# Gated transformer kernel: gates folded into weights, biases as products of ones, normalisation on ScalarE with a shift from GpSimd, expert picks on GpSimd, new orders

### What does this kernel compute?

```
x = x + tanh(g_xattn[0]) * L0_xattn(layernorm(x), ctx)       # 4 heads of 64, out @ Wo.T + bo
x = x + tanh(g_ffn[0])   * L0_ffn(layernorm(x))              # x @ (W + lora).T + b
x = x + tanh(g_xattn[1]) * L1_xattn(layernorm(x), ctx, ctx)  # one head of 256, biases on q, k, v
x = x + tanh(g_ffn[1])   * L1_ffn(layernorm(x))              # 16 heads of 16 over x itself, plus 8 experts, top 2 of a softmax gate
```

### Which lines change?

- The gates leave the loop. `tanh(g)` is multiplied once into Wo, into W plus lora, into the value weights of the third block and the value columns of the last one, and into the bias rows (POOL, first batch only). DVE's `gate_scales`, `gr1` and the gating of `rec2` go; the residual sums take a constant, or `rr1`, and a plain base.
- The biases bo and b are added by one more product in `project_o` and `ffn0`: `ones16` times a packed row (`b_o`, `b_f`). The third block's value bias sits in the row of `wv1` that the ones column of the context meets. POOL's three base sums go, and with them `xg`, `x1g`, `x2g`. x is loaded a second time into `x0` for the first residual sum (`load_x0`).
- `normalise` moves from DVE to ACT as `Identity(scale * x + bias)`; the bias is `-mean * rstd`, a third step of POOL's `rstd`.
- `gate_pick`, `gate_combine` (the sum of the picks), `gate_weights` and `gate_scaled` move from DVE to POOL; the reciprocal stays on DVE as `gate_recip`.
- Steps are cut in two where they waited on themselves (`norm0_sums` and `norm0`, `norm2_sums` and `norm2`, `max2` per half, `q2_lower` and `k2_lower`, `combine_copy` and `combine_lo`).
- The order of every engine is new, and the boundary of the iteration is moved: `project_vg`, `values0` and `query_keys` end PE's body. A sixth stage f holds DVE's `norm2`, POOL's `finish` and SP's `store`.
- POOL's clearing of the padded probabilities covers the padding alone.

```diff
-STAGES = 5
+STAGES = 6
...
             def project_o(b):
...
-                    oT_hi[:, c, :], oT_lo[:, c, :], lin_hi[:, WO, c, :], lin_lo[:, WO, c, :])]).then_inc(wo_s.sem, 1)
+                    oT_hi[:, c, :], oT_lo[:, c, :], lin_hi[:, WO, c, :], lin_lo[:, WO, c, :])] + [(ones16, b_o)]).then_inc(wo_s.sem, 1)
...
-                    h[:, c, :], l[:, c, :], lin_hi[:, WF, c, :], lin_lo[:, WF, c, :])]).then_inc(f0_s.sem, 1)
+                    h[:, c, :], l[:, c, :], lin_hi[:, WF, c, :], lin_lo[:, WF, c, :])] + [(ones16, b_f)]).then_inc(f0_s.sem, 1)
...
+            def normalise(n, src, b):
+                act.wait_ge(ln[n].sem, ln[n].after("shift", b))
+                if past(b - 1):
+                    act.wait_ge(xTs[n].sem, xTs[n].after("ps", b - 1))
+                act.activation(xn[n][:], src[:], ACT.Identity, bias=ln_sh[n][:], scale=ln_rs[n][:]).then_inc(ln[n].sem, 1)
...
-            def residual(ch, step, b, dst, bank, gate, base, base_s, frees):
...
-                stt(dst[:], bank[0:LQ, 0:D], gate, base[:], ALU.mult, ALU.add).then_inc(ch.sem, 1)
+            def residual(ch, step, b, dst, bank, base, free, fstep, lnn):
...
+                stt(dst[:], bank[0:LQ, 0:D], rr1[:] if ch is o1_s else 1 / (SX * SW), base[:], ALU.mult, ALU.add).then_inc(ch.sem, 1)
...
+                pool.wait_ge(ln[n].sem, ln[n].after("rstd", b))
+                pool.nop(nofuse=True)
+                pool.tensor_scalar(ln_sh[n][:], ln_mv[n][:, 0:1], ln_rs[n][:], -1.0, ALU.mult, ALU.mult).then_inc(ln[n].sem, 1)
...
+            def gate_wo(a):
+                if first(a):
+                    pool.wait_ge(linear_in, 2 * DMA)
+                    pool.wait_ge(gates_s.sem, gates_s.after("tanh", 0))
+                    pool.tensor_scalar(lin[:, WO], lin[:, WO], th[:, 0:1], None, ALU.mult).then_inc(gated_s.sem, 1)
...
+            def gate_pick(d):
+                pool.wait_ge(gate_s.sem, gate_s.after("indexf", d))
...
+                pool.tensor_scalar(pick0[:], iota, topf[:, 0:1], top[:, 0:1], ALU.is_equal, ALU.mult).then_inc(gate_s.sem, 1)
+                pool.tensor_scalar(pick1[:], iota, topf[:, 1:2], top[:, 1:2], ALU.is_equal, ALU.mult).then_inc(gate_s.sem, 1)
...
+            def gate_weights(d):
+                pool.wait_ge(gate_s.sem, gate_s.after("comb", d))
+                pool.wait_ge(rs_s.sem, rs_s.after("recip", d))
```

More of the change, by code:

```diff
@@ L173, in flamingo_kernel @@
         filled = sem("filled")
-        gates_s = chain("gates_s", "tanh scales rows")
+        gates_s = chain("gates_s", "tanh")
+        gated_s = chain("gated_s", "wo b_lin wf wv wvg b_vg")
+        blin_s = chain("blin_s", "scaled half packed")
         lora_s = chain("lora_s", "ps1 t1 ps2 t2 ps added")
@@ L190, in flamingo_kernel @@
         vps = chain("vps", "ps hi lo")
-        ln = [chain(f"ln{n}", "stats mean_var var_eps rstd xn") for n in range(4)]
+        ln = [chain(f"ln{n}", "stats mean_var var_eps rstd shift xn") for n in range(4)]
         xTs = [chain(f"xT{n}s", "ps hi lo") for n in range(4)]
-        xg_s, x1g_s, x2g_s, acc_s = (chain(n, "sum") for n in ("xg_s", "x1g_s", "x2g_s", "acc_s"))
+        acc_s = chain("acc_s", "sum")
         qs = chain("qs", "ps hi lo")
@@ L1186, in body @@
+                if DD: mean_var(3, d)
                 if EE: probs2_lo(0, e)
                 if EE: probs2_lo(1, e)
[L1188 to L1195 removed]
@@ L1196, in body @@
-                if DD: wex_lo_half(3, d)
-                if EE: norm2(e)
-                if C: normalise(2, x2, c)
-                if B: probs0_lo(0, b)
-                if DD: xT_lo(3, d, bankD, moe[NG - 1], "ps")
-                if C: xT_lo(2, c, bankC, qps, "ps")
-                if B: probs0_lo(1, b)
-                if A: keys_lo(a)
-                if A: stats(0, xin, x_in, "x", a)
-                if DD: v2_lower(d)
-                if A: mean_var(0, a)
-                if DD: gate_negmax(d)
@@ L1220, in _ @@
+                if DD: wex_lo_half(1, d)
+                if A: ctxT_lo(0, a)
+                if B: A_lower(b)
+                if DD: bias_experts(d)
+                if A: bias_lin(a)
             iterations(dve, body)
@@ L1260, in ctxT_hi, with gate_scaled @@
+            def gate_scaled(d):
+                pool.wait_ge(gate_s.sem, gate_s.after("bias", d))
+                if past(d - 1):
+                    pool.wait_ge(moe[NG - 1].sem, moe[NG - 1].after("odd", d - 1))
+                pool.nop(nofuse=True)
+                pool.tensor_scalar(cgS[:], cgb[:, 0:E], 1 / (SX * SW), None, ALU.mult).then_inc(gate_s.sem, 1)
             def ctxT_hi(a):
```

437 lines of the change are left out of this document (230 added, 207 removed).

### What does the profiler show before the change?

One profiled execution on the slowest core, in us unless ns is written; L12 is line 12 of the kernel. 1 busy time (PEld: TensorE's weight loads), 2 busy tenths in 40 slices (PEclk: granted clock), 3 DMA queues, 4 the chain that ended last, 5 costly groups with the idle time before them and its releaser, 6 DMA issues. The chain is left out here.

```text
span 962.1 us, 34570 instructions
## 1 busy us (share of the span) xinstructions
PE 842.9 (88%) x11700; PEld 663.7 (69%) x11700; DVE 821.5 (85%) x1979; ACT 562.4 (58%) x1230; POOL 505.0 (52%) x692
## 2 busy tenths in 40 slices
PE   5578898999999999999999999999999999998875
PEld 2457776777777767777776777777677777776653
DVE  4678899888989988898998888999988898999664
ACT  2444666655666666656666665666665566666443
POOL 4122665454566555556665555566545456655443
PEclk9787999999999999999999999999999999999998
DMA  8211122121112221111122121112212111211100
GB/s 302 67 56 46 51 69 68 51 67 53 44 56 65 67 64 55 60 49 53 58 67 67 51 66 51 48 53 67 67 51 67 54 44 56 65 51 48 37 6 11
DMA packets 37298, 58.49 MB, mean 61 GB/s; under 512 B 5644, under 2 KB 23938, under 8 KB 37140
## 3 DMA queue, kind: packets, MB, share of 16 engines
q1 hardware_dynamic: 37268, 58.10, 18.9%
HBM read 34.44 MB, written 3.67 MB: 40 GB/s over the span
## 5 line engine op out<-in xcount | busy, mean ns | idle before, releaser
L1275 POOL TENSOR_TENSOR acc<-part,acc 112x256 f32<-112x256 f32 x256 | 269.9, 1054 | 38.9 <-DVE acc L1150 20.2
L1246 POOL TENSOR_SCALAR ln_ve<-ln_mv 112x1 f32<-112x1 f32 x128 | 32.4, 253 | 203.5 <-DVE ln_mv L963 203.5
L813 ACT ACTIVATE part<-bankE,cgS 112x256 f32<-112x256 f32 x256 | 107.7, 476 | 32.9 <-DVE cgS L1113 22.5
L1258 POOL TENSOR_TENSOR xg<-xin,gbrow 112x256 f32<-112x256 f32 x32 | 25.2, 787 | 187.3 <-DVE x L1022 187.3
L323 PE MATMUL bankE<-wexs_hi,xT_hi 128*112 128x512 f16 x256 | 99.9, 390 | 16.3 <-ACT part L813 16.3
L1058 DVE TENSOR_TENSOR p_lo<-p2T,p_hi 112x896 f16<-112x896 f32 x64 | 95.2, 1526 | 9.4 <-ACT p_hi L804 9.4
L323 PE MATMUL bankE<-wexs_hi,xT_lo 128*112 128x512 f16 x256 | 96.9, 379 | 0.0
L323 PE MATMUL bankE<-wexs_lo,xT_hi 128*112 128x512 f16 x256 | 96.9, 379 | 0.0
L1250 POOL TENSOR_TENSOR ln_rs<-ln_ve,cst 112x1 f32<-112x1 f32 x128 | 72.8, 569 | 10.7
L796 ACT ACTIVATE p2T<-quad 112x896 f32<-112x896 f32 x64 | 55.3, 915 | 22.2 <-PE quad L571 22.2
L1120 DVE TENSOR_REDUCE mx<-quad 112x8 f32<-112x896 f32 x64 | 66.8, 1086 | 1.2 <-issue 0.2
(11 more groups left out here) (237 smaller groups left out, 3341.3 us busy)
## 6 DMA issues: line engine op xcount, KB each, us to landing
ctf<-in_ctx_T SPq DMA_DIRECT2D x32, 375.0 KB, 3.0
ctn<-in_ctx_n SPq DMA_DIRECT2D x32, 375.0 KB
kvB<-kvA SPq DMA_DIRECT2D x32, 281.2 KB, 2.4
kc<-kvB SPq DMA_DIRECT2D x32, 187.5 KB
xin<-in_x SPq DMA_DIRECT2D x32, 112.0 KB, 2.0
out_x<-xout SPq DMA_DIRECT2D x32, 112.0 KB, 2.2
wex<-in_w_exp SPq DMA_DIRECT2D x1, 2048.0 KB, 9.9
kcA<-kvB SPq DMA_DIRECT2D x32, 46.9 KB
```

The lines of the kernel that those rows point to most:

```text
L813: act.activation(part[:, e, :], bankE[0:LQ, n * D:(n + 1) * D], ACT.Identity, scale=cgS[:, e:e + 1])\
L1275: pool.tensor_tensor(acc[:], part[:, 2 * j + n, :], acc[:], ALU.add).then_inc(moe_sum[j].sem, 1)
```

### How long did it take before?

| | us |
|---|---|
| median of three runs | 963.12 (962.2 to 964.64) |
| the profiled execution, its own time | 963.9 |
| its span, first to last instruction | 962.1 |
| mean granted clock of PE, share of full speed | 0.977 |
| busy: PE, DVE, ACT, POOL | 842.9, 821.5, 562.4, 505.0 |

### What happened to the run time?

Run time went down by 4.2%.

The changed kernel takes 923.47 us (median of 4 runs, 922.53 to 924.63) beside 963.88 us for the kernel before on the same chip: a ratio of 0.9584, 95% interval 0.9565 to 0.9602. The profiled execution took 922.53 us, its span is 920.5. Forecast were 924.0 us and 903 to 955, so the time is right to 0.5 us. Why it comes out there is another matter: the circle that the forecast summed (PE from project_k to scores0, DVE from max0 to kvA) isn't what sets the time, and the wait that does set it was not in the forecast.

The account below looks back on a forecast made before the run. DVE was taken to bound the kernel before; the new period, 19.70 (PE) plus 6.75 (DVE) plus 0.1 for experts(3), is 26.5 us. 27 intervals save 37 us, the tail 3: 963.9 - 40 gives 924 us, range 903 to 955.

Parts of the forecast that it names:

- The sum: Whole run: 1.38 us less in each of 27 intervals (37 us), start 0, tail -3, together -40 us.
- DVE is the bound: Kernel before: DVE runs nearly end to end and sets the 27.85 us period, with PE some 2.3 us behind.
- What leaves DVE: Normalise, picks, cgb, cgS and rec2's gating leave DVE: 3.45 us per batch, busy time 25.00 to about 21.5.
- The circle over kvA to project_k, 26.45: PE from project_k to scores0, 19.70 us, plus DVE from max0 to kvA, 6.75, closes the new period.
- Everything else I found is early: All other waits checked in the new orders, such as scores2, max2_T and norm_T(1), have 0.1 us or more to spare.
- PE as the bound (907): Rival: fast p_lo and kvA put the circle under PE's floor of 25.75; period 25.9, 907 us, chance 0.20.
- ACT: Four normalise steps come to ACT at 0.55 us each, 2.2 a period, hidden by its 10.6 us of idle time.
- The two products: Two products of ones (b_o, b_f) come to PE, 0.11 us each, 0.22 us a period.
- The remnant at experts(3): PE at experts(3): normalise(1) ahead of weigh_experts(2) on ACT costs 0 to 0.5 us, taken as 0.1.
- Slower by the gate chain on POOL: Rival: five gate steps on POOL end last, deciding from 0.58 us a step; at 1.0 us, 986 us; chance 0.13.
- What would show it: Signs: 26.5 us period, DVE idle before max0 and combine_copy, PE gaps at project_k and experts(3), p_lo fast and slow.
- the hidden 0.45 of "issue": DVE's 0.45 us gap where its loop body starts should be hidden behind a long kvA step.

Follow-up runs that it names:

- e11: The kernel before with one added constant DVE step ahead of max2: 976.36 us, ratio 1.0137.
- e10: The kernel before with DVE's two p_lo steps reading one input in place of two: 934.49 us, ratio 0.9707.
- e5: The kernel before with one added constant DVE step ahead of recip1: 963.52 us, ratio 1.000.
- e8: e1's kernel with two added constant DVE steps between the second p_lo and kvA's lower parts: 911.40 us, ratio 0.9475.
- e1: The changed kernel with rstd(2) moved ahead of add_experts(2) on GpSimd: 893.24 us, ratio 0.9263.
- e9: e1's kernel without the two products of ones in project_o and ffn0, biases left out: 887.99 us, ratio 0.9217.
- e3: The changed kernel with the four normalise steps back on DVE and the shift on GpSimd gone: 913.67 us, ratio 0.9486.
- e4: The changed kernel with gate_pick, gate_combine, gate_weights and gate_scaled back on DVE: 968.73 us, ratio 1.0055.
- e7: The kernel before, in its old orders, with the four normalise steps on ScalarE and a shift from GpSimd: 1050.09 us, ratio 1.0896.
- e12: e7's kernel with rstd(2) moved ahead of the adds of add_experts(1) and (2) on GpSimd: 979.41 us, ratio 1.0158.
- e2: The changed kernel with DVE's two p_lo steps reading one input and writing zero: 892.25 us, ratio 0.925.

### Why was the prediction right, and where it wasn't?

- **The sum.** Steady part -37 forecast, -36.5 measured; start 0, measured -3.3; tail -3, measured -1.7. The start was mis-sized as the time to the first acc holds three rounds that are already lighter on DVE: project_k of the first batch is 4.3 us later than before (17.11 against 12.83), scores0 of the fourth 3.0 us earlier (97.59 against 100.57). Together -41.6 beside -40.
- **"DVE is the bound."** Half right. The step ahead of max2 came through (e11) and the shorter p_lo too (e10), the one ahead of recip1 did not (e5): there the path runs over PE and ACT and comes back at xT_lo, in the gap of 0.18 us that the prediction saw and passed over, and DVE's busy time ahead of it held waits for POOL. The reading failed in taking an order without gaps for work.
- **What leaves DVE.** 21.5 us forecast, 20.54 measured. The p_lo pair and kvA alone got 1.4 us shorter than in rows 5, which more than covers the difference.
- **The circle over kvA to project_k, 26.45.** Too long. p_lo took 2.06 us and not 2.6, since POOL's adds end (497.47) before it starts, kvA's two steps 1.08 and not 1.45: 0.9 us. PE's part came out shorter as well: project_k to the next scores0 is 495.28 + 26.54 - 501.48 = 20.34, with a wait of 1.07 in it, so 19.27 and not 19.70. That makes 25.1; by e8 the circle in e1's kernel is 24.95.
- **"Everything else I found is early."** This is the step that failed. norm_T(2) was 1.07 us late. The prediction doesn't name it among the waits that it looked at; its only price for a power was 0.57, and rstd(2)'s place behind add_experts(2) was not set against mean_var(2)'s end. Without any wait PE repeats every 25.44 us (e1); the forecast's circle was 1.0 us above that by mistake, and the missed wait put 1.07 us on it. So the period came out at 26.53 beside 26.5: two errors that cancel, not the mechanism.
- **PE as the bound (907).** Its conditions came true, p_lo at 2.06 the pair and kvA at 0.54, but the missed wait stood in its way; without that wait (e1) it is what happens. Its floor of 25.75 was too high: PE was busy 25.28 us at a period of 25.43. The two products were priced right (0.22; e9: 0.17).
- **ACT.** 0.55 a step taken, 0.60 measured. The estimate of 585 ns from "What ACT_TABLE_LOAD costs" in the Trainium skill's "ScalarE: Activation LUTs" is within 15 ns of it. The remnant at experts(3), 0.1 us, is 0.12 in the trace. That the step's cost is hidden was right, that the hand-over of four steps to ACT brings something was not: in these orders, with the held chain in them, undoing it gains 10 us (e3).
- **Slower by the gate chain on POOL.** Not so: the five steps take 1.61 us against 1.5 forecast, none near 0.58. PE waits nowhere for cgS; only ACT's part does, 0.49 us. The Trainium skill's "GPSIMD Engine Reference", "Engine selection", has POOL about twice as slow on two inputs and roughly at line rate on one. The prediction put the twofold on a pick, which reads one tile and two columns; the trace has 0.41 and 0.39 against DVE's 0.28, and for the sum of the picks, which has two inputs, 0.20 against 0.17. The chain's move was the largest gain of all parts looked at (e4).
- **What would show it.** The period, the idle notes before max0 (0.28) and combine_copy (0.39), normalise at 0.6 and the hidden 0.45 of "issue" were right; the PE gap at kvA and the p_lo pair split into a fast and a slow one were wrong.

What stays open: how the 40 us divide between moved work and new orders. e4 and e3 price two parts within the new orders, e7 one within the old; they don't add up, since each part meets other waits. POOL's three base sums, which left too, were not tested alone; in the kernel before, a p_lo pair shorter by 0.94 us was worth 0.92 us a period (e10), and in the changed one the pair is shorter by 0.56 to 1.05. And e12's kernel was not taken further to see whether normalise on ScalarE can gain in the old orders at all.

### What carries over to other kernels?

Before a tiny step is moved to GpSimd, or a step of a normalisation chain put in its queue, list which VectorE steps will run beside it, and what stands ahead of it in the queue against the time its input is ready; one line moved in that queue was worth 30 us here, as much as three quarters of the whole change. An engine without gaps is not yet the bound: lengthen it by a known step at two places and see which comes through. And when a forecast hits, look whether the wait that it named is in the trace.

### What did the runs show of the hardware?

- GpSimd steps of one column a partition take 0.55 to 0.57 us (power) or 0.2 to 0.3 alone, and 0.76 to 2.17 beside VectorE steps that read SBUF. One that started in the second of a pair of such steps ended 0.42 us after the last of two more that followed (the changed kernel); another ended 0.42 us after the first of two, and the second of them started late (e2). The Trainium skill, "SBUF — State Buffer", section "Who interferes with whom", has this as an exclusive lock on a port pair that the two engines share, held for a whole instruction, and for a VectorE step with two inputs in SBUF against GpSimd reading there. The traces agree that the two hold each other up (2.17, 1.25), and in the other direction: VectorE's pick of 0.29 us took 0.74 beside GpSimd's add (e4).
- So VectorE's busy time holds waits: the p_lo pair took 3.11 us with GpSimd's adds beside it, 2.06 without.
- In two periods of three of e7 a wait of 1.9 us on PE was followed by some 3 us at a granted clock of 0.50 (1.2 GHz), and 1.8 us of delay became 3.4; in the third the same wait was followed by a clock of 1.00. Behind the waits of 1.03 us in e12 and 1.07 in the changed kernel it is 1.00.
